# DLRM tower: the Gram of a tile in four blocks, with first-layer products of the preceding tile between them

## Chip, cores and metric

One core of one Trainium2 chip. The metric is the time of one execution in microseconds (us) on the device; the median of the runs counts.

## What is computed

A recommendation model's interaction layer and top tower, for 512 samples. Each sample has one dense vector and 26 rows gathered from tables, all of 128 numbers. All pairs of the 27 vectors are multiplied, and the 351 products and the dense vector (it enters the first layer twice) pass through three dense layers.

```python
e = stack([tbl_f[ids[:, f]] for f in range(26)], axis=1)     # 512 x 26 x 128
combined = concatenate([dense[:, None, :], e], axis=1)        # 512 x 27 x 128
pairs = einsum('bfd,bgd->bfg', combined, combined)[:, iu0, iu1]   # 351 per sample
h = concatenate([dense, pairs, dense], axis=1)                # 512 x 607
h = maximum(h @ W_top1 + b_top1, 0)                           # 512
h = maximum(h @ W_top2 + b_top2, 0)                           # 256
y = h @ W_top3                                                # 1
```

All is float32.

## The kernel before

The batch is cut into four tiles of 128 samples. `feat` holds, for every sample, the 27 vectors as columns ("classes"), some of them twice. Eight small tables (`ONE_HOT`) are not gathered: their rows come from products of the table with one-hot matrices (`hot_products`, lines 244 to 263, in chunks of 125 rows), for all four tiles at once, and ScalarE copies them into `feat` (`keep_class`). A ninth table (`LATE`) is done so for the last 256 samples alone; the other tables are gathered by GpSimd, row by row, with indirect DMAs (line 230), in five groups of up to four tables a tile. TensorE turns a group (`turn_rows`, line 273) into one half of `rows_ps`, and ScalarE copies it into `feat` (`keep_rows`, line 421), a group of four tables as 128x512. Tiles 0 and 1 have 18 gathered tables (the last group holds two), tiles 2 and 3 have 17 (the last group holds one). GpSimd's gathers of a group wait until the group of two tiles earlier has been turned (line 227).

For each tile then follow, in this order on TensorE:

- `gram_products` (line 286): 128 small products of a sample's vectors with themselves, which the profile shows as 256 matmuls, each with its weight load. They fill `gram_ps`. VectorE transposes it (line 530) and packs the pairs with three copies (line 545).
- `layer1_dense` (line 309): the dense part of the first layer, for three of its four quarters of 128 outputs; the fourth comes later (line 316).
- `turn_pairs` (line 298): three transposes of the packed pairs. VectorE copies them to `pairs_t` (line 552).
- `layer1_pairs` (line 319): the pairs' part of the first layer. ScalarE takes the relu of the even quarters (line 429), VectorE of the odd ones (line 555).
- `layer2` (line 334) with its relus (lines 435 and 506), and `layer3` (line 342), whose y ScalarE keeps (line 439).

The rows of the tile to come are turned between these steps. Which groups are turned where is written out by hand in `FILL`: ahead of the pairs, behind them, and behind the first layer. ScalarE and VectorE work through lists of steps that were written in the same order. A queue stands still while its next instruction waits.

A first-layer quarter takes two products for its dense part and six for its pairs in the profile's count, and layer 2 takes sixteen.

The quarters of the first layer share PSUM tiles with others (`h1_ps`): with `dense_ps`, with two stretches of `gram_ps`, and with `pairs_ps`. So a tile's Gram waits for the relus of the preceding tile (lines 280 to 282), and the first layer waits until VectorE has read the Gram (line 307).

SyncE issues the loads of tables and weights early on, and stores y at the end.

Of the kernel before, what the change touches and what calls it, by code (L numbers as in the profile page):

```python
# [13 lines left out]
BATCH, DIM = 512, 128  # L14
TABLES = 26
FEATURES = TABLES + 1
P = 128
# [35 lines left out]
FILL = [([], [1, 2], [3, 4])] + [([0, 1], [2, 3], [4])] * (TILES - 3) + [([0, 1], [2], [3, 4]), ([], [], [])]  # L53
# [27 lines left out]
def dlrm_tower_kernel(nc, dense, ids, hot_ids, tables, w_dense, w_pairs, b1, w2, b2, w3, out):  # L81
# [3 lines left out]
    with ExitStack() as ctx:  # L85
# [6 lines left out]
        def sem(name):  # L92
# [37 lines left out]
        pairs_ps = ps("pairs_ps", [P, 4, P])  # L130
        dense_ps = ps("dense_ps", [P, TILES, P])
        h2_ps = ps("h2_ps", [P, H2C, 4 * P])
        y_ps = h2_ps[0:1, 0, P:2 * P]

        h1_ps = [dense_ps[:, 0, :], gram_ps[:, 0:4, :].rearrange("p a b -> p (a b)"),
                 gram_ps[:, P // 8:P // 8 + 4, :].rearrange("p a b -> p (a b)"), pairs_ps[:, 0, :]]
        hot_ps = [h2_ps[:, 1, :], pairs_ps[:, :, :].rearrange("p a b -> p (a b)")]
# [98 lines left out]
        def _(pe):  # L236
            def turn_dense():
                pe.wait_ge(ident_ready, 1)
                pe.wait_ge(dense_in, 16)
                for t in range(TILES):  # L240
                    last = nc.tensor.transpose(dense_ps[:, t, :], dense_sb[:, t, :], ident[:, :])
                last.then_inc(dense_turned, 1)

            def hot_products(q):
                if q >= 2:
                    pe.wait_ge(hot_feat_ready, q)
                for k in range(chunks(q)):
# [28 lines left out]
            def gram_products(t):  # L276
                pe.wait_ge(feat_ready, (t + 1) * NG)
                if t == 0:
                    pe.wait_ge(hot_feat_ready, 1 + len(ONE_HOT))
                if t >= 1:  # L280
                    pe.wait_ge(h1_even, 2 * t)
                    pe.wait_ge(h1_odd, 2 * t)
                for i in range(P // 4):
# [5 lines left out]
                last.then_inc(gram_done, 1)  # L289

            def turn_pairs(t):
                pe.wait_ge(packed, t + 1)
                if t == 0:
                    pe.wait_ge(hot_feat_ready, 2 + len(ONE_HOT))
                else:
                    pe.wait_ge(h1_odd, 2 * t)
                for n in range(PAIR_TILES):
                    last = nc.tensor.transpose(pairs_ps[0:PAIR_ROWS, n, :],
# [3 lines left out]
            def layer1_dense(t):  # L302
                if t == 0:
                    pe.wait_ge(w1_in, 48)
                    pe.wait_ge(w1x_ready, 1)
                    pe.wait_ge(hot_feat_ready, 1)
                pe.wait_ge(gram_ready, t + 1)
                for m in range(H1C - 1):
                    nc.tensor.matmul(h1_ps[m], w1x[:, m * P:(m + 1) * P], feat[:, t * P:(t + 1) * P, 0],  # L309
                                     start=True, stop=False)  # L310

            def layer1_pairs(t):
                pe.wait_ge(pairs_ready, t + 1)
                for m in range(H1C):
                    if m == H1C - 1:
                        nc.tensor.matmul(h1_ps[m], w1x[:, m * P:(m + 1) * P], feat[:, t * P:(t + 1) * P, 0],
                                         start=True, stop=False)
                    for n in range(PAIR_TILES):
                        last = nc.tensor.matmul(h1_ps[m], w1p[:, n, m * P:(m + 1) * P], pairs_t[:, n, :],  # L319
                                                start=False, stop=n == PAIR_TILES - 1)  # L320
                    last.then_inc(h1_done, 1)

            def layer2(t, first=0, end=H1C):
                if t == 0:
                    pe.wait_ge(w2_in, 48)
                    pe.wait_ge(hot_feat_ready, 3 + len(ONE_HOT))
                if t >= 1 and first == 0:
# [264 lines left out]
```

## Time and profile before

| | |
|---|---|
| median of 3 runs | 125.4 us (124.86 to 126.2) |
| span of the profiled execution | 124.5 us |
| TensorE matmul / weight load | 94.9 us (76%) / 80.3 us (65%) |
| VectorE | 53.5 us (43%) |
| ScalarE | 66.2 us (53%) |
| GpSimd | 76.9 us (62%) |

The profile shows one execution, and its times count from the start of the span. A busy engine is not an engine at its peak, and matmuls overlap each other and the weight loads (PEld). "Issue" is time in which an engine waited for nothing that the profile shows. PEclk is the share of its full clock that TensorE was granted.

### The profile page before, as it was taken

To read this page: it belongs to the slowest core of one execution; us is meant where nothing else is said; L and a number is where in the kernel's file an instruction comes from. 1 tells how busy PE (TensorE), PEld (TensorE's weight loads), DVE (VectorE), ACT (ScalarE), POOL (GpSimd) and SP (SyncE) were. 2 spreads that over 40 slices of the span, in tenths; PEclk is the share of its full clock that TensorE was granted. 3 is DMA by queue.
4 is the path that set the end of the run, shared out by engine and by line. 5 is a ranking of instruction groups with operands and counts; after the bars stand their busy time and mean duration, and the time that the engine had idled before them with its cause. 6 is when DMAs were issued, how large, how long until landed. Compare 5 with 4: busy or idle time off the path is not lost.

```text
span 124.5 us, 3394 instructions
## 1 busy us (share of the span) xinstructions
PE 94.9 (76%) x1478; PEld 80.3 (65%) x1478; DVE 53.5 (43%) x116; ACT 66.2 (53%) x89; POOL 76.9 (62%) x77
## 2 busy tenths in 40 slices
PE   0009628908999898929994999969999799839992
PEld 0008417706888685817774999858997689739790
DVE  2048048193967799467059612105211612006211
ACT  4025070499999999799992255307721562301111
POOL 2888878787988778888788878787878720000000
PEclk9999995897799999995899999999999999985999
DMA  2899968558688699995431212121212110000000
GB/s 45 193 237 227 222 150 232 151 176 213 170 221 231 165 264 229 244 220 140 126 105 28 63 47 63 47 63 47 63 47 63 47 47 0 5 0 5 0 0 1
DMA packets 7618, 14.31 MB, mean 115 GB/s; under 512 B 2477, under 2 KB 3501, under 8 KB 7604
## 3 DMA queue, kind: packets, MB, share of 16 engines
q1 hardware_dynamic: 5364, 9.51, 30.3%
q0 software_dynamic: 2240, 4.59, 14.8%
q8 instruction: 11, 0.18, 0.6%
q14 instruction: 3, 0.02, 0.1%
HBM read 14.10 MB, written 0.00 MB: 113 GB/s over the span
## 4 chain that ended last, share of the span: by engine, by line
PE 39%; DMA 25%; ACT 16%; issue 10%; SPq 5%; DVE 3%; ACTq 0%
DMA table<-tbl 25%; PE gram_ps L286 11%; PE h_ps L334 6%; PE gram_ps L319 4%; ACT feat L408 4%; ACT feat L407 4%; PE rows_ps L273 3%; SPq L195 3%; PE gram_ps L309 3%; PE dense_ps L319 3%; ACT distance L395 2%; ACT feat L421 2%; PE pairs_ps L319 2%; ACT table_hi L383 2%; PE dense_ps L309 2%
## 5 line engine op out<-in xcount | busy, mean ns | idle before, releaser
L230 POOL DMA_INDIRECT rows<-tbl,ids_sb x70 | 76.2, 1088 | 22.7 <-issue 20.4
L498 DVE TENSOR_SCALAR hot<-hot_ids_sb,row_no 125x512 fp32r<-125x512 int32 (+1 forms) x68 | 27.0, 467 | 5.3 <-DMA hot_ids_sb<-hot_ids 5.3
L261 PE MATMUL h_ps<-hot,table_hi 125*128 125x512 f32 (+1 forms) x38 | 16.0, 429 | 13.3 <-DVE table_lo L488 9.2
L421 ACT COPY feat<-rows_ps 128x512 f32<-128x512 f32 (+2 forms) x20 | 19.8, 1047 | 7.5 <-PE rows_ps L273 7.4
L488 DVE TENSOR_TENSOR table_lo<-table,table_hi 125x1024 fp32r<-125x1024 f32 (+2 forms) x10 | 12.2, 1225 | 17.2 <-ACT table_hi L383 17.2
L383 ACT CAST table_hi<-table 125x1024 fp32r<-125x1024 f32 (+2 forms) x10 | 10.4, 1040 | 17.1 <-DMA table<-tbl 17.1
L261 PEld LDWEIGHTS h_ps<-hot,table_hi 125*128 125x128 f32 x38 | 8.3, 218 | 15.4 <-DVE table_lo L488 9.2
L286 PE MATMUL gram_ps<-feat 128*32 128x32 f32 x1024 | 13.1, 201 | 6.1 <-issue 4.8
L261 PE MATMUL pairs_ps<-hot,table_hi 125*128 125x512 f32 x30 | 14.1, 469 | 3.7 <-ACT feat L408 2.9
L286 PEld LDWEIGHTS gram_ps<-feat 128*32 128x32 f32 x1024 | 11.1, 111 | 8.3 <-issue 6.9
L262 PE MATMUL h_ps<-hot,table_lo 125*128 125x512 f32 (+1 forms) x38 | 15.2, 410 | 0.0
L262 PE MATMUL pairs_ps<-hot,table_lo 125*128 125x512 f32 x30 | 13.6, 453 | 0.0
L530 DVE STREAM_TRANSPOSE gram<-gram_ps 128x1024 f32<-128x1024 f32 x4 | 5.0, 1247 | 15.0 <-PE gram_ps L286 15.0
L273 PE MATMUL rows_ps<-ident,rows 128*128 128x128 f32 x70 | 10.2, 274 | 0.7 <-issue 0.7
L261 PEld LDWEIGHTS pairs_ps<-hot,table_hi 125*128 125x128 f32 x30 | 6.9, 229 | 5.8 <-ACT feat L408 3.4
L273 PEld LDWEIGHTS rows_ps<-ident,rows 128*128 128x128 f32 x70 | 8.2, 141 | 2.0 <-issue 1.3
L262 PEld LDWEIGHTS h_ps<-hot,table_lo 125*128 125x128 f32 x38 | 8.3, 219 | 1.4
L334 PE MATMUL h_ps<-h,w_sb 128*128 128x128 f32 x64 | 9.0, 296 | 0.0
L395 ACT ACTIVATE distance<-hot_ids_sb,minus_row_no 125x512 f32<-125x512 int32 x12 | 8.7, 721 | 0.1
L334 PEld LDWEIGHTS h_ps<-h,w_sb 128*128 128x128 f32 x64 | 8.4, 209 | 0.1
L408 ACT COPY feat<-h_ps 128x512 f32<-128x512 f32 (+1 forms) x5 | 5.5, 1094 | 4.6 <-PE h_ps L262 4.6
L401 ACT ACTIVATE act_hot<-distance 125x512 fp32r<-125x512 f32 x12 | 7.6, 632 | 0.4
(52 smaller groups left out, 103.0 us busy)
## 6 DMA issues: line engine op xcount, KB each, us to landing
hot_ids_sb<-hot_ids SPq DMA_DIRECT2D x9, 250.0 KB
table<-tbl SPq DMA_DIRECT2D x4, 560.0 KB
table<-tbl SPq DMA_DIRECT2D x4, 448.0 KB
rows<-tbl,ids_sb POOLq DMA_INDIRECT x70, 6.3
w1p<-w_pairs SPq DMA_DIRECT2D x1, 702.0 KB
w1d<-w_dense SPq DMA_DIRECT2D x1, 512.0 KB
w_sb<-w SPq DMA_DIRECT2D x1, 512.0 KB
table<-tbl SPq DMA_DIRECT2D x2, 224.0 KB
```

The lines of the kernel that those rows point to most:

```text
L230: nc.gpsimd.indirect_dma_start(rows[:, t % 2, c - GATHER0, :], None, tables[f - 1], bass.IndirectOffsetOnAxis(ap=ids_sb[:, t, f - 1:f], ax ...
L261: nc.tensor.matmul(rows_t, table_hi[:, q % 3, k, :], moving, start=k == 0, stop=False)
L262: nc.tensor.matmul(rows_t, table_lo[:, q % 2, k, :], moving, start=False, stop=k == chunks(q) - 1).then_inc(hot_used, 1)
L273: last = nc.tensor.transpose(rows_ps[:, n % 2, s, :], rows[:, t % 2, c - GATHER0, :], ident[:, :])
L286: last = nc.tensor.matmul(gram_ps[32 * j:32 * j + STAT, i, 0:MOVING], feat[:, b, STAT0:STAT0 + STAT], feat[:, b, 0:MOVING], start=True, st ...
L319: last = nc.tensor.matmul(h1_ps[m], w1p[:, n, m * P:(m + 1) * P], pairs_t[:, n, :], start=False, stop=n == PAIR_TILES - 1)
L334: last = nc.tensor.matmul(h2_ps[:, m, 0:P], w2_sb[:, k, m * P:(m + 1) * P], h1[:, k, :], start=k == 0, stop=k == H1C - 1)
L383: nc.scalar.copy(table_hi[:, q % 3, first:end, :], table[:, q % 3, first:end, :]).then_inc(hi_ready, 1)
L395: nc.scalar.activation(distance[:, :], hot_ids_sb[:, q, :], ACT.Abs, bias=minus_row_no[:, counts.index(chunks(q)), k:k + 1]).then_inc(dist ...
L421: nc.scalar.copy(own[:, :, c0:c0 + k].rearrange("d b s -> d s b"), rows_ps[:, n % 2, 0:k, :]).then_inc(feat_ready, 1)
L488: nc.vector.tensor_tensor(table_lo[:, q % 2, first:end, :], table[:, q % 3, first:end, :], table_hi[:, q % 3, first:end, :], ALU.subtract) ...
L498: nc.vector.tensor_scalar(hot[:, n % HOT_RING, samples(q)], hot_ids_sb[:, q, samples(q)], row_no[:, counts.index(chunks(q)), k:k + 1], Non ...
```

## The change

- The Gram is cut into four blocks of 8 of its 32 steps (`GRAM_BLOCKS`), 64 matmuls each in the profile's count.
- In tile 0, the late table's one-hot products go between the blocks (`LATE_BLOCKS`). The Gram waits for `hot_feat_ready` 10 instead of 9.
- In tiles 1 and 2, the blocks have the four first-layer quarters of the preceding tile between them. Then follow the preceding tile's layer 2, rows of the next tile, the pairs of this tile, the preceding tile's layer 3, and the rest of the rows.
- Before the last tile's Gram, all layers of tile 2 are finished. That Gram stays in one piece.
- The PSUM tiles are dealt anew: quarters of the first layer lie in `left_ps` and `right_ps`, two to a bank, and the transposes of the pairs have `turn_ps`.
- Layer 2 computes one half of its outputs after the other instead of both in turn, and signals each.
- The lists of ScalarE and VectorE follow the new order.

```diff
-FILL = [([], [1, 2], [3, 4])] + [([0, 1], [2, 3], [4])] * (TILES - 3) + [([0, 1], [2], [3, 4]), ([], [], [])]
+FILL = [([1, 2, 3, 4], []), ([0, 1, 2], [3, 4]), ([0, 1], [])]
+LAST_FILL = [[2], [3], [4]]
+GRAM_BLOCKS = [(0, 8), (8, 16), (16, 24), (24, 32)]
+LATE_BLOCKS = [(0, 3), (3, 6), (6, 8), (8, 10)]
...
+        left_ps = ps("left_ps", [P, 4, P])
+        right_ps = ps("right_ps", [P, 4, P])
+        turn_ps = ps("turn_ps", [P, 4, P])
+        out_ps = ps("out_ps", [P, 4, P])
+        h1_turns = [left_ps[:, 0, :], right_ps[:, 0, :], left_ps[:, 1, :], right_ps[:, 1, :]]
+        h1_last = [left_ps[:, 0, :], right_ps[:, 0, :], rows_ps[:, 0, 0, :], rows_ps[:, 1, 0, :]]
+        h2_ps = [out_ps[:, 0, :], left_ps[:, 2, :]]
...
-            def gram_products(t):
-                pe.wait_ge(feat_ready, (t + 1) * NG)
-                if t == 0:
-                    pe.wait_ge(hot_feat_ready, 1 + len(ONE_HOT))
-                if t >= 1:
-                    pe.wait_ge(h1_even, 2 * t)
-                    pe.wait_ge(h1_odd, 2 * t)
-                for i in range(P // 4):
+            def gram_products(t, first=0, end=P // 4):
+                if first == 0:
+                    pe.wait_ge(feat_ready, (t + 1) * NG)
+                    if t == 0:
+                        pe.wait_ge(hot_feat_ready, 2 + len(ONE_HOT))
+                    if t >= 1:
+                        pe.wait_ge(gram_ready, t)
+                for i in range(first, end):
...
+            def layer1_dense(t, m):
+                if t == 0 and m == 0:
...
+                    pe.wait_ge(hot_feat_ready, 3 + len(ONE_HOT))
+                if t >= 1 and m == 0:
+                    pe.wait_ge(h2_odd, t)
+                if t >= 1 and m == 1:
+                    pe.wait_ge(h1_odd, 2 * t)
+                if t < TILES - 1 and m >= 2:
+                    pe.wait_ge(h1_odd if m % 2 else h1_even, 2 * t + 1)
+                if t == TILES - 1 and m == 2:
+                    pe.wait_ge(feat_ready, TILES * NG)
...
+            for (first, end), (k0, k1) in zip(GRAM_BLOCKS, LATE_BLOCKS):
+                gram_products(0, first, end)
+                hot_products(len(HOT) - 1, k0, k1)
+            turn_rows(1, FILL[0][0])
+            turn_pairs(0)
+            turn_rows(1, FILL[0][1])
+            for t in range(1, TILES - 1):
+                gram_products(t, *GRAM_BLOCKS[0])
+                layer1(t - 1, 0)
+                gram_products(t, *GRAM_BLOCKS[1])
+                layer1(t - 1, 1)
+                gram_products(t, *GRAM_BLOCKS[2])
+                layer1(t - 1, 2)
+                layer1(t - 1, 3)
+                gram_products(t, *GRAM_BLOCKS[3])
+                layer2(t - 1)
+                turn_rows(t + 1, FILL[t][0])
                 turn_pairs(t)
+                layer3(t - 1)
+                turn_rows(t + 1, FILL[t][1])
+            t = TILES - 1
+            for m in range(H1C):
+                layer1(t - 1, m)
+            turn_rows(t, LAST_FILL[0])
+            layer2(t - 1)
+            turn_rows(t, LAST_FILL[1])
+            layer3(t - 1)
+            turn_rows(t, LAST_FILL[2])
+            gram_products(t)
+            for m in range(H1C):
+                layer1_dense(t, m)
+            turn_pairs(t)
+            for m in range(H1C):
+                layer1_pairs(t, m)
+            layer2(t)
+            layer3(t)
...
         @block.scalar
...
+            keep_class(LATE_CLASS, hot_ps[q % 2], LATE_FROM, BATCH)
+            keep_rows(1, FILL[0][0] + FILL[0][1])
+            for t in range(1, TILES - 1):
+                relu1_even(t - 1)
+                relu2_even(t - 1)
+                keep_rows(t + 1, FILL[t][0])
+                keep_y(t - 1)
+                keep_rows(t + 1, FILL[t][1])
+            t = TILES - 1
+            relu1_even(t - 1)
+            keep_rows(t, LAST_FILL[0])
+            relu2_even(t - 1)
+            keep_rows(t, LAST_FILL[1])
+            keep_y(t - 1)
+            keep_rows(t, LAST_FILL[2])
+            relu1_even(t)
+            relu2_even(t)
+            keep_y(t)
...
         @block.vector
...
+            pack(0)
+            keep_pairs(0)
+            for t in range(1, TILES - 1):
+                relu1_odd(t - 1)
+                pack(t)
+                relu2_odd(t - 1)
+                keep_pairs(t)
+            t = TILES - 1
+            relu1_odd(t - 1)
+            relu2_odd(t - 1)
+            pack(t)
+            keep_pairs(t)
+            relu1_odd(t)
+            relu2_odd(t)
```

## Rows read from the trace of the kernel before

**Rows 1.** The page: busy us, share and instructions by engine; instruction packets, MB, share.

```profile
PE 94.9 (76%) x1478; PEld 80.3 (65%) x1478; DVE 53.5 (43%) x116; ACT 66.2 (53%) x89; POOL 76.9 (62%) x77
...
q8 instruction: 11, 0.18, 0.6%
```

**Rows 2.** The chain of waits in order of time: start us, us, what.

```profile
65.41 1.70 issue
...
82.33 0.89 issue
...
105.53 1.37 ACT feat L421 x2
...
108.83 2.19 issue
...
111.92 2.01 PE h_ps L334 x8
...
116.34 0.94 PE dense_ps L319 x6
```

**Rows 3.** DMA in 108 to 111.5 us: 40 slices' busy tenths; packets, MB, share.

```profile
DMA  0008000000000000000000000000000000000000
...
q8 instruction: 1, 0.02, 2.2%
```

**Rows 4.** The timeline, four Grams: start us, us, engine, line, operation, tiles, shape, count, idle before.

```profile
63.07 2.34 PE L286 MATMUL gram_ps<-feat 128*32 128x32 f32 x178
...
78.86 3.47 PE L286 MATMUL gram_ps<-feat 128*32 128x32 f32 x216
...
93.21 3.70 PE L286 MATMUL gram_ps<-feat 128*32 128x32 f32 x255
...
106.95 1.88 PE L286 MATMUL gram_ps<-feat 128*32 128x32 f32 x199 [0.45 <-ACT feat L421]
```

**Rows 5.** The chain of waits, products of tile 0.

```profile
68.47 0.12 PE h_ps L261
...
70.61 0.49 PE dense_ps L309 x2
...
72.41 0.87 PE rows_ps L273 x8
...
75.82 0.67 PE pairs_ps L319 x6
...
77.14 1.79 PE h_ps L334 x16
```

**Rows 6.** The timeline: transposes, ScalarE's copies, and GpSimd's last gather.

```profile
63.88 0.98 ACT L408 COPY feat<-pairs_ps 128x384 f32<-128x384 f32 x1
...
76.96 1.60 ACT L421 COPY feat<-rows_ps 128x512 f32<-128x512 f32 x2 [1.23 <-PE rows_ps L273]
...
84.09 1.09 PE L273 MATMUL rows_ps<-ident,rows 128*128 128x128 f32 x8
84.20 0.25 ACT L439 COPY y_sb<-h_ps 1x128 f32<-1x128 f32 x1 [4.80 <-PE h_ps L342]
...
84.78 2.09 ACT L421 COPY feat<-rows_ps 128x512 f32<-128x512 f32 x2 [0.33 <-PE rows_ps L273]
...
99.39 0.94 POOL L230 DMA_INDIRECT rows<-tbl,ids_sb  x1 [0.30 <-PE rows_ps L273]
```

**Rows 7.** The timeline, VectorE: one-hots of the late table, packing, copy of the pairs.

```profile
65.73 2.79 DVE L498 TENSOR_SCALAR hot<-hot_ids_sb,row_no 125x256 fp32r<-125x256 int32 x9
...
83.97 1.25 DVE L530 STREAM_TRANSPOSE gram<-gram_ps 128x1024 f32<-128x1024 f32 x1 [4.58 <-PE gram_ps L286]
...
85.25 0.65 DVE L545 COPY pairs<-gram 128x135 f32<-128x135 f32 x3
...
115.73 0.56 DVE L552 COPY pairs_t<-pairs_ps 117x384 f32<-117x384 f32 x1 [1.41 <-PE pairs_ps L298]
```

**Rows 8.** Busy us by stretch, PE PEld DVE ACT POOL (instructions); PEclk, DMA share, GB/s.

```profile
107.79:111.20 3.41, 1.22 (x145) 1.11 (x135) 0.00 (x0) 0.00 (x0) 0.00 (x0) 1.00 0.02 5
111.20:114.61 3.41, 3.41 (x69) 3.35 (x59) 2.23 (x5) 0.37 (x1) 0.00 (x0) 0.50 0.02 5
```

More of the change, by code:

```diff
@@ L240, in turn_dense, with hot_products @@
                 for t in range(TILES):
-                    last = nc.tensor.transpose(dense_ps[:, t, :], dense_sb[:, t, :], ident[:, :])
+                    last = nc.tensor.transpose(turn_ps[:, t, :], dense_sb[:, t, :], ident[:, :])
                 last.then_inc(dense_turned, 1)
-            def hot_products(q):
-                if q >= 2:
+            def hot_products(q, first=0, end=None):
+                end = chunks(q) if end is None else end
+                if q >= 2 and first == 0:
                     pe.wait_ge(hot_feat_ready, q)
-                for k in range(chunks(q)):
+                for k in range(first, end):
                     if k == 0:
@@ L288, in gram_products @@
                                                 start=True, stop=True)
-                last.then_inc(gram_done, 1)
+                if end == P // 4:
+                    last.then_inc(gram_done, 1)
             def turn_pairs(t):
                 pe.wait_ge(packed, t + 1)
[L293 to L296, printed above, removed]
+                if t >= 1:
+                    pe.wait_ge(pairs_ready, t)
@@ L305, in layer1_dense @@
                     pe.wait_ge(w1x_ready, 1)
[L306 to L321, printed above, removed]
@@ new lines, in layer1_dense, with layer1_pairs @@
+                nc.tensor.matmul(h1_ps(t)[m], w1x[:, m * P:(m + 1) * P], feat[:, t * P:(t + 1) * P, 0],
+                                 start=True, stop=False)
+            def layer1_pairs(t, m):
+                if m == 0:
+                    pe.wait_ge(pairs_ready, t + 1)
+                for n in range(PAIR_TILES):
+                    last = nc.tensor.matmul(h1_ps(t)[m], w1p[:, n, m * P:(m + 1) * P], pairs_t[:, n, :],
+                                            start=False, stop=n == PAIR_TILES - 1)
+                last.then_inc(h1_done, 1)
@@ L335, in layer2 @@
                                                 start=k == 0, stop=k == H1C - 1)
-                if end == H1C:
                     last.then_inc(h2_done, 1)
@@ L526, in _, with pack @@
                 make_hot(q, 0, dve_chunks(q))
-            for t in range(TILES):
+            def pack(t):
                 dve.wait_ge(gram_done, t + 1)
```

97 lines of the change are left out of this document (28 added, 69 removed).

## Prediction

> **What bounds the kernel now.** I read the page first, then the chain of waits in order of time, then the timeline from 62 us on, because the diff leaves what runs before the first Gram as it is. The page says that no engine is full [rows 1]: TensorE is busy 76% of the span, ScalarE 53%. So what counts is where TensorE waits. From 63.07 us on the chain is almost all TensorE work, with gaps called "issue" inside the Grams: 1.70, 0.89 and 2.19 us [rows 2]. ScalarE bounds it once, in 1.37 us of copies ahead of the last Gram.
>
> What are the gaps? In 108 to 111.5 us the core moves one packet: 0.02 MB of instructions at 108.3 us [rows 3]; TensorE, stopped since 108.83, goes on at 111.02 [rows 2]. The page counts 11 such packets for TensorE's 1478 + 1478 instructions, 0.18 MB [rows 1], so one holds about 256 (2956 / 11.5, an estimate). The last Gram ran 199 of its 256 matmuls (each with a weight load) in 1.88 us, 9.4 ns each, before it stopped [rows 4]. I read this as instruction supply: a block is asked for when the one ahead of it is entered. Entry lies 128 matmuls before the stop, at 107.6 us; the next block is usable at 111.02, 3.4 us later. A Gram that eats 256 instructions in 1.2 to 2 us must stop once.
>
> The Trainium skill (Runtime: NRT & Kernel Launch, "Instruction fetch mechanics") has blocks of 256 instructions too, but calls a crossing mostly hidden. The trace disagrees, with 2.19 us. By the page, spreading the Gram would save no stop.
>
> **The change, priced part by part.** All prices are at full clock. A Gram block of 64 matmuls costs 0.91 us by tile 2's Gram (255 in 3.70, small gaps included), 1.04 by tile 1's (216 in 3.47), 0.60 by the last Gram's 9.4 ns [rows 4]. I take 0.91, the middle one: gathers run beside the blocks as they did there. One quarter of layer 1 is 0.49 + 0.67 = 1.16, layer 2 is 1.79, a group of four transposes 0.44 (eight in 0.87), so the pairs' three 0.33, and layer 3's four products 0.44 at the same 0.11 each [rows 5]. On ScalarE a row group costs 1.04 (two in 2.09), one of two tables 0.6 (1.60 for a four and a two), one of a single table 0.33 (1.37 less 1.04 [rows 2]), y 0.26 (0.25 and a hand-off); the first copy starts 0.69 after its transposes start [rows 6]. VectorE packs in 1.90 (1.25 + 0.65) [rows 7].
>
> *Tile 0.* The first Gram now waits for `hot_feat_ready` 10, not 9: for the 128x384 copy that ends at 64.86 [rows 6]. Start 64.9, 1.8 later than 63.07. Its first block (13.1 ns each, 0.84 [rows 4]) ends at 65.74. Late products 0 to 2 wait for VectorE's one-hots, which come every 0.31 from 65.73 on [rows 7]: 66.97. Three more blocks (2.52) and seven late chunks at 0.24 (two products of 0.12 [rows 5], 1.67) give 71.16; before, they ended at 70.61. The stop of 1.70 goes: its block is asked for about 65.5 and reached about 69.0.
>
> Next come all four groups of tile 1, and on TensorE only the pairs behind them. `rows_ps` has two halves, so the third group waits for the copy of the first. ScalarE starts at 71.16 + 0.69 = 71.85 (the late class is copied by then), and 3 x 1.04 + 0.6 end at 75.57. Gram 1 starts at 75.62. It started at 78.86 [rows 4], but 4.64 of layer 1 and 1.79 of layer 2 lay ahead of it and are now owed.
>
> *Loop of tile 1.* Four blocks and four quarters: 3.64 + 4.64 = 8.28, to 83.90. A block and a quarter eat 144 instructions in 2.07, so 256 take about 3.7, over the 3.4 needed: the stop of 0.89 goes. Layer 2 to 85.69, and here the gain is spent: only now are tile 2's rows turned. ScalarE's copies, which before lay beside layer 1, stand in one line: first copy 85.69 + 0.69 = 86.38, four groups 4.16, y 0.26, the single table 0.33 = 91.13. Gram 2 waits for them: 91.18. TensorE itself has 8.28 + 1.79 + 1.32 + 0.33 + 0.44 + 0.55 = 12.71, so it idles 2.85. The loop takes 15.56; before, Gram 1 to Gram 2 took 14.35 [rows 4].
>
> *Loop of tile 2 and what follows.* Gram 2 with layer 1 to 99.46, layer 2 101.25, two groups 102.13, pairs 102.46, layer 3 102.90; all TensorE. Then tile 2's own layer 1, with no Gram to lie beside: 107.54; group 2 107.98, layer 2 109.77, group 3 110.21. ScalarE copies group 3 from 110.46 to 111.50, then y 111.76, then group 4 112.09. Gram 3 starts at 112.14; it was 106.95 [rows 4], with half of layer 2 and a layer 3 still owed. Gathers don't set this: the last is issued at 99.39 [rows 6]. GpSimd's queue waits for the transposes of two tiles earlier. Those of tile 1 end by 74.2 in the new order, and tile 3's 17 gathers begin near 79.4 (16 steps of 0.94 + 0.30 back from 99.39), so nothing in it moves. SyncE's loads lie ahead of all this, its one store behind.
>
> *Last tile.* The Gram is in one piece, behind a wait. It has two block boundaries as before and keeps 4.97 (106.95 to 111.92, stop included): 117.11. Four dense products (1.96) cover the packing: 119.07. Pairs 0.33, their copy and hand-offs 0.63 (an estimate: 0.56 [rows 7] and a little on each side), 120.03. Before, 8.14 lay between this point (116.34 [rows 2]) and the end of the span; 0.49 of it was a dense product that now lies ahead, and layer 2 by halves lets ScalarE's relu start early, for which I take off 0.2. So 7.45: span **127.5**, 3.0 over 124.5.
>
> Edits that I cost at nothing: the new waits of quarters 2 and 3 for a relu in the same bank are covered by a Gram block and a quarter or, in tile 2's layers, by one quarter of 1.16; without that cover they cost some 0.4 each (an estimate: a copy of one table, 0.33, and a hand-off). The moved PSUM tiles change no instruction's shape.
>
> The profiled execution has a span of 124.5; the median of the runs is 125.4. I add the same 0.9: 128.4 us.
>
> **Rivals.**
>
> *The copies hide after all* (faster). Then TensorE alone sets the pace: 71.16 + 1.53 + 0.33 = 73.05 for Gram 1, + 12.71 = 85.76 for Gram 2, + 19.58 = 105.34 for Gram 3, + 15.34 = 120.7, or 121.6 us. It decides once 3.0 of the 6.8 us that I count as idle (2.6, 2.85 and 1.4 ahead of the three Grams) are covered, that is if a group's copy cost about 0.7 instead of 1.04 (some nine copies stand in these lines). For it: ScalarE is only half busy. Against: two copies took 2.09 where they stood in a row, and the code puts them behind layer 2. Chance 0.10.
>
> *The last Gram's stop goes* (same). If TensorE's idle time ahead of the Gram lets the block come early, 2.2 goes: 125.3, 126.2 us. Against: a block seems to be asked for on entry, and entry lies behind the wait. Chance 0.09.
>
> *Blocks run at 9.4 ns.* The quarters would hide the small gaps in the Gram: 0.60 for 0.91. But 576 instructions at 3.4 us per 256 hold a loop's first part at 7.65, so 0.6 a loop: 1.2 less, 127.2 us. Chance 0.12.
>
> *The clock falls in the new gaps.* After 1.22 us of work in 3.41 the granted clock fell from 1.00, which is 2.4 GHz, to 0.50, 1.2 GHz [rows 8]. Ahead of Gram 1 TensorE would work about 1.0 of 3.4, ahead of Gram 2 about 1.4. At 0.50 eight products of layer 2 took 2.01, 0.25 each against 0.11 [rows 2, 5], so a fallen stretch, which holds about one quarter's six products and a block, costs about 0.9: 129.3 us for one, 130.2 for two. Chance 0.14. The Trainium skill (TensorE: Matmul & The Clock Gate, "HAM oscillation — how this bites in real kernels") warns of waits between bursts in this way; in this trace one such wait was paid for.
>
> *The stops stay.* If they belong to the Gram whatever lies between its blocks, the 0.89 of tile 1 comes back: 129.3 us. Chance 0.05.
>
> **How the numbers follow.** My forecast has 0.50: 128.4 us; its own range, by block prices of 0.60 (1.2 less) to 1.04 (8 x 0.13 = 1.0 more), is 127.2 to 129.4. A measurement of this kernel can tell about 1% from no change: 124.1 to 126.7. Copies hidden, and a little of the second rival, give faster 0.12; the rest of that one and the lower edge of mine give same 0.16; slower 0.72. The range 125.3 to 130.3 leaves out the hidden copies below, and fallen stretches with dear blocks above.
>
> **What would show it.** Right: Gram 0 starts near 64.9; Gram 1 near 75.6, with copies out of `rows_ps` back to back ahead of it; no issue gap over 0.5 us in Grams 1 and 2; TensorE idle for some 1.6 us ahead of Gram 2, until such a copy ends; Gram 3 near 112, with a stop of about 2.2. Wrong: Gram 2 ahead of 89.5, or Gram 3 ahead of 108, or a last Gram without a stop. The weakest step is that ScalarE's copies line up behind layer 2.

## Result and profile after

The changed kernel takes 131.68 us (median; 130.37 to 133.18), the kernel before 125.8 (124.86 to 126.65): 1.0464 times as long (95% interval 1.034 to 1.0587). Here and below, ratios with an interval go by the executions near the fastest of each kernel and medians by all of them, so that a ratio need not be the quotient of two medians. The forecast said slower, 128.4, with a range up to 130.3. The sign was right; the size was 3.3 us short and outside the range.

The profiled execution of the changed kernel took 130.37 us, with a span of 128.6. Its page, in the order of [rows 1], and PEclk (tenths of full clock, 40 slices of 3.2 us):

```profile
span 128.6 us, 3389 instructions
...
PE 98.2 (76%) x1478; PEld 81.9 (64%) x1478; DVE 53.4 (42%) x116; ACT 65.1 (51%) x89; POOL 77.3 (60%) x77
...
PEclk9999975699999999999657976999999999999999
```

TensorE runs the same 1478 matmuls as before, and its 3.3 us more are a higher price for them: a lower mean clock (0.934, before 0.945) and, as shown below, dearer first products behind a Gram block. How much is which was not separated. The start of each Gram in four traces, and the stretches between them (e5 and e11 are the same changed kernel in later runs):

| us | Gram 0 starts | 0 to 1 | 1 to 2 | 2 to 3 | 3 to end | 0 to end |
|---|---|---|---|---|---|---|
| before [rows 4] | 63.07 | 15.79 | 14.35 | 13.74 | 17.53 | 61.4 |
| forecast | 64.9 | 10.72 | 15.56 | 20.96 | 15.36 | 62.6 |
| after | 62.35 | 13.28 | 16.45 | 21.01 | 15.47 | 66.2 |
| e5 | 64.19 | 12.59 | 16.14 | 20.75 | 18.6 | 68.1 |
| e11 | 65.08 | 12.29 | 16.22 | 20.74 | 15.33 | 64.6 |

From Gram 2 on, after keeps to the forecast within 0.15 us a stage. The surplus lies ahead: 2.56 between Grams 0 and 1, 0.89 between Grams 1 and 2. The chain of waits of after shows what stands there (start us, us, what; for before see [rows 2] and [rows 5]):

```profile
65.77 1.02 PE gram_ps L299 x64
...
67.31 0.21 PE left_ps L275
...
69.59 0.12 PE left_ps L275
...
71.53 0.66 ACT feat L441
72.20 3.38 ACT feat L454 x4
...
75.63 1.11 PE gram_ps L299 x60
...
77.50 1.28 PE left_ps L334 x6
...
80.30 0.67 PE right_ps L334 x6
80.97 0.69 PE gram_ps L299 x51
81.66 0.66 PE left_ps L327 x2
82.32 0.67 PE left_ps L334 x6
82.99 0.49 PE right_ps L327 x2
...
90.66 1.37 ACT feat L454 x2
...
92.08 0.78 PE gram_ps L299 x51
...
112.75 0.29 ACT feat L454
...
113.09 1.80 PE gram_ps L299 x121
114.89 2.18 issue
```

Read it in two passes. First, the copies: Gram 1 waits for four copies in a row, Grams 2 and 3 each for ScalarE's last copy, as forecast. Second, equal work at unequal price: a late product 0.21 and then 0.12, the pairs' six products of a quarter 1.28 and then 0.67. The windows of after say why (busy us of PE, PEld, DVE, ACT, POOL, with instructions; PEclk, DMA share, GB/s; [rows 8] has the same view of before):

```profile
58.68:62.09 3.41, 0.27 (x3) 0.03 (x1) 0.44 (x1) 3.41 (x7) 2.60 (x3) 1.00 0.46 130
62.09:65.50 3.41, 2.43 (x70) 2.33 (x70) 3.41 (x9) 1.23 (x3) 2.69 (x3) 0.50 0.24 64
65.50:68.92 3.42, 3.42 (x118) 2.93 (x120) 0.94 (x3) 0.00 (x0) 2.50 (x4) 0.50 0.16 42
...
72.33:75.75 3.42, 1.53 (x23) 1.11 (x26) 1.01 (x4) 3.24 (x4) 2.79 (x3) 1.00 0.21 58
75.75:79.16 3.41, 3.41 (x104) 3.12 (x105) 0.00 (x0) 0.28 (x1) 2.50 (x4) 0.50 0.23 59
```

TensorE stood almost still (0.27 us of 3.41) while ScalarE copied ahead of Gram 0; then it was granted 0.50, which is 1.2 GHz, for 6.8 us. Ahead of Gram 1 it worked 1.53 of 3.42, and 0.50 came again for 3.4. The forecast had the second of these waits as a place for a fall. It did not have the first, which is the longer one, though its own first step (Gram 0 now waits for one more copy) lengthened it:

```profile
61.26 0.95 ACT L441 COPY feat<-right_ps 128x384 f32<-128x384 f32 x1
...
62.35 1.08 PE L299 MATMUL gram_ps<-feat 128*32 128x32 f32 x64 [3.40 <-ACT feat L441]
```

(The timeline of after: start us, us, engine, line, operation, and in brackets the idle time before.) TensorE idled 3.40 us until that copy had ended.

### The profile page after: what moved, and what is told of

It reads as the page before. It is cut to its first block, busy times and chain, and to the rows that moved or that the text cites. A ratio compares the mean times of both kernels' runs of the same rounds, so it can differ in the third digit from the quotient of the medians.

```text
span 128.6 us, 3389 instructions
## 1 busy us (share of the span) xinstructions
PE 98.2 (76%) x1478; PEld 81.9 (64%) x1478; DVE 53.4 (42%) x116; ACT 65.1 (51%) x89; POOL 77.3 (60%) x77
## 4 chain that ended last, share of the span: by engine, by line
PE 40%; DMA 26%; ACT 17%; issue 7%; SPq 6%; DVE 3%; ACTq 0%; DVEq 0%
DMA b_sb<-b 15%; DMA table<-tbl 11%; PE gram_ps L299 9%; ACT feat L454 7%; PE left_ps L334 4%; PE right_ps L334 4%; ACT feat L441 4%; PE left_ps L327 4%; ACT feat L440 4%; SPq L207 3%; PE out_ps L351 3%; PE right_ps L327 3%; PE left_ps L351 3%; PE rows_ps L286 3%; DVE table_lo L524 2%
## 5 line engine op out<-in xcount | busy, mean ns | idle before, releaser
L274 PE MATMUL left_ps<-hot,table_hi 125*128 125x512 f32 (+1 forms) x38 | 17.1, 452 | 12.2 <-DVE table_lo L524 8.8
L299 PE MATMUL gram_ps<-feat 128*32 128x32 f32 x1024 | 13.6, 210 | 8.3 <-ACT feat L441 3.4
L274 PEld LDWEIGHTS left_ps<-hot,table_hi 125*128 125x128 f32 x38 | 8.9, 233 | 14.7 <-DVE table_lo L524 8.8
L274 PE MATMUL right_ps<-hot,table_hi 125*128 125x512 f32 x30 | 13.9, 462 | 3.8 <-ACT feat L441 2.7
L275 PE MATMUL left_ps<-hot,table_lo 125*128 125x512 f32 (+1 forms) x38 | 16.0, 424 | 0.0
L462 ACT ACTIVATE h<-left_ps,b_sb 128x128 f32<-128x128 f32 x7 | 2.6, 367 | 24.5 <-PE left_ps L334 24.5
L275 PE MATMUL right_ps<-hot,table_lo 125*128 125x512 f32 x30 | 13.4, 447 | 0.0
L592 DVE TENSOR_SCALAR h<-right_ps,b_sb 128x128 f32<-128x128 f32 x7 | 2.5, 351 | 23.5 <-PE right_ps L334 23.5
L286 PE MATMUL rows_ps<-ident,rows 128*128 128x128 f32 x70 | 10.5, 276 | 2.1 <-ACT feat L454 2.1
L274 PEld LDWEIGHTS right_ps<-hot,table_hi 125*128 125x128 f32 x30 | 6.6, 220 | 5.9 <-ACT feat L441 3.2
L275 PEld LDWEIGHTS left_ps<-hot,table_lo 125*128 125x128 f32 x38 | 9.0, 236 | 1.4
L441 ACT COPY feat<-left_ps 128x512 f32<-128x512 f32 (+1 forms) x5 | 5.5, 1094 | 8.2 <-PE left_ps L275 8.2
```

What stands on the lines that cost most here:

```text
L274: nc.tensor.matmul(rows_t, table_hi[:, q % 3, k, :], moving, start=k == 0, stop=False)
L275: nc.tensor.matmul(rows_t, table_lo[:, q % 2, k, :], moving, start=False, stop=k == chunks(q) - 1).then_inc(hot_used, 1)
L286: last = nc.tensor.transpose(rows_ps[:, n % 2, s, :], rows[:, t % 2, c - GATHER0, :], ident[:, :])
L299: last = nc.tensor.matmul(gram_ps[32 * j:32 * j + STAT, i, 0:MOVING], feat[:, b, STAT0:STAT0 + STAT], feat[:, b, 0:MOVING], start=True, st ...
L441: nc.scalar.copy(feat[:, lo:hi, c], src[:, lo:hi]).then_inc(hot_feat_ready, 1)
```

## Experiments

The theory: the order of the row copies costs what was forecast, and what exceeds the forecast is the clock that falls behind the waits ahead of Grams 0 and 1. Rivals: the new wait of Gram 0 itself is the cause; the blocks bring nothing or hurt. Each run has the kernel before on its own chip beside it.

### The new wait of Gram 0: e1_wait9

```diff
                     if t == 0:
-                        pe.wait_ge(hot_feat_ready, 2 + len(ONE_HOT))
+                        pe.wait_ge(hot_feat_ready, 1 + len(ONE_HOT))
...
             def turn_pairs(t):
                 pe.wait_ge(packed, t + 1)
+                if t == 0:
+                    pe.wait_ge(hot_feat_ready, 2 + len(ONE_HOT))
```

> The changed kernel, with one part undone: the first Gram waits for `hot_feat_ready` 9 again, and the wait for 10 moves to the pairs of tile 0. Theory A (ScalarE's copies in a line set the start of each Gram): Gram 1 starts when ScalarE has copied tile 1's rows, behind the late products, so an earlier Gram 0 is worth what it brings the late products forward; VectorE's one-hots hold those, so at most some 0.9 us, and Gram 0 starts 1.3 to 1.8 us earlier. Theory C (the excess over the forecast is the slow clock behind TensorE's wait ahead of Gram 0): the wait falls from 3.4 to about 1.6 us, the clock stays at 1.00 in Gram 0, and 2 to 3 us go.

Measured: 131.27 us (130.71 to 132.63), 1.0328 [1.0153, 1.0503] of before. Its timeline:

```profile
60.92 0.77 PE L299 MATMUL gram_ps<-feat 128*32 128x32 f32 x64 [1.68 <-ACT feat L443]
...
63.95 2.78 DVE L536 TENSOR_SCALAR hot<-hot_ids_sb,row_no 125x256 fp32r<-125x256 int32 x9
64.45 0.55 PE L274 MATMUL left_ps<-hot,table_hi 125*128 125x256 f32 x1 [2.76 <-DVE hot L536]
```

Gram 0 does start earlier, at 60.92, and TensorE then waits 2.76 us for VectorE's one-hots of the late table, which come when they came anyway. Gram 1 starts at 75.94, against 75.63. The wait was moved and not removed, and the granted clock was 0.50 from 62.9 to 69.7 all the same. Gram 0's wait by itself is not the cause; late one-hots stand right behind it.

This trace shows one thing more. Ahead of Gram 2 TensorE waits for a copy for 1.28 us, as in after, and here the clock fell behind that wait:

```profile
90.25:93.65 3.40, 2.12 (x73) 1.65 (x71) 0.00 (x0) 1.52 (x4) 2.72 (x3) 1.00 0.25 63
93.65:97.05 3.40, 3.40 (x76) 3.10 (x75) 0.00 (x0) 0.37 (x1) 2.56 (x3) 0.50 0.22 57
```

Gram 2 to 3 took 22.42 us here and 21.01 in after, where the clock stayed at 1.00 behind the same wait.

### The clock held by unused products: e2, e9, e12, with e5 and e11 beside them

All of these leave the work as it is and add products whose result nobody reads, in the places where TensorE waits. e2 fills the waits ahead of Grams 0 and 1:

```diff
+            for _ in range(3):
+                busy(512)
             for (first, end), (k0, k1) in zip(GRAM_BLOCKS, LATE_BLOCKS):
...
-            turn_rows(1, FILL[0][0])
+            turn_rows(1, [1, 2])
+            busy(512)
+            turn_rows(1, [3, 4])
             turn_pairs(0)
+            busy(256)
```

> The changed kernel with extra products into a PSUM tile that nobody reads at that time: three of 512 columns ahead of the first Gram's wait, one of 512 between the row groups of tile 1 and one of 256 behind the pairs of tile 0. They compute nothing that is used. Theory C (slow clock): granted clock 1.00 from 62 to 79 us, Gram 0 to Gram 1 takes 10.7 instead of 13.3 us, and the time falls by 2.5 to 3.3. Theory A alone: no gain, and up to 0.9 us more. Instruction supply by blocks of 256: the five products are 20 instructions more, so the last Gram's stop comes 10 matmuls earlier, after about 179 of 256 instead of 189, and still lasts about 2.2 us; if the stop belongs to the Gram and not to the count of instructions, it stays at 189.

Measured: 131.09 us (127.38 to 132.81), 1.0346 [1.0176, 1.0516]. Its profiled execution took 127.38 us, span 125.6. Its windows, in the stretches of after's:

```profile
58.68:62.09 3.41, 3.07 (x11) 1.28 (x9) 0.75 (x2) 3.41 (x6) 2.76 (x3) 1.00 0.46 130
62.09:65.50 3.41, 2.41 (x134) 2.15 (x134) 3.41 (x8) 1.44 (x3) 2.84 (x2) 1.00 0.19 47
75.75:79.16 3.41, 3.25 (x138) 2.90 (x139) 0.35 (x1) 0.37 (x1) 2.76 (x3) 1.00 0.23 61
```

With TensorE busy ahead of Gram 0 the clock stays at 1.00, and 134 Gram matmuls and products run between 62.09 and 65.50, where 70 ran in after. Gram 0 to the end takes 63.0 us, 0.4 more than forecast. But the median is no better than after's: other executions of e2 are 131 to 133 us long, and I have no trace of them. So the waits were filled throughout, on two chips: e9_busy_all and e12_busy_all_5 are one kernel, e2 and these lines (`busy_gram` writes into `gram_ps` once VectorE has read it):

```diff
-                turn_rows(t + 1, FILL[t][0])
+                turn_rows(t + 1, FILL[t][0][:2])
+                if t == 1:
+                    busy_gram(t)
+                turn_rows(t + 1, FILL[t][0][2:])
                 turn_pairs(t)
                 layer3(t - 1)
                 turn_rows(t + 1, FILL[t][1])
+                if t == 1:
+                    busy_gram(t)
+                    busy_gram(t)
...
             turn_rows(t, LAST_FILL[2])
+            busy_gram(t - 1)
             gram_products(t)
```

e5_after_again and e11_after_5 are the changed kernel without an edit.

> The changed kernel with products that are not used for anything in every wait that its trace shows: three ahead of the first Gram, two in tile 0's rows (as in the earlier run), one between tile 2's second and third row group, two ahead of Gram 2 and one ahead of Gram 3, 0.86 us each at full clock. Only waits are filled, no order is changed. Theory C (the excess over the forecast is the falling clock): the mean granted clock of the executions rises from 0.91 to 0.95 to 0.95 or more, and the median from 131.7 to 132.4 towards 129.3 us. If the excess has another cause: median as the changed kernel's, or up to 1 us more.

> The changed kernel once more, unaltered, beside the next three on one chip. Theory C (slow clock) says that its executions differ by where the granted clock falls: the sum at full clock is a span of about 125.3 to 127.5 us by the start of the first Gram (62.4 to 64.9), and each stretch at 0.50 behind 62 us adds 0.8 to 2.5. So a profile with the clock at 1.00 from 62 us on has Gram 0 to the end in about 62.6 us, and one with falls has 64 to 67.

> The changed kernel, beside the same kernel with its waits filled, on one chip and in more executions than before. Theory C (clock): its trace shows one or more stretches at 0.50 behind 62 us, and from Gram 0 to the end 64 us or more; median 131.5 to 132.5. Rival D (the start): the excess over the forecast lies ahead of Gram 0, which then starts later than 64.9 in the trace, and the rest takes 62.6 to 63.5.

> The changed kernel with its waits filled by products that are not used for anything. Theory C: no stretch at 0.50 between Gram 0 and the last Gram in the trace, 62.6 to 63.5 us from Gram 0 to the end, and the median 1.5 us or more below the changed kernel's beside it. Rival D: the median within 1 us of it.

| | median us (range, executions) | ratio to before | Gram 0 to end in the trace |
|---|---|---|---|
| e5, changed kernel | 132.36 (130.21 to 134.15, 4) | 1.0501 [1.0406, 1.0596] | 68.1 |
| e11, changed kernel | 131.55 (130.68 to 133.64, 6) | 1.0457 [1.0343, 1.0571] | 64.6 |
| e9, all waits filled | 131.19 (130.01 to 133.15, 6) | 1.0438 [1.0335, 1.054] | 62.9 |
| e12, the same, on e11's chip | 130.71 (127.92 to 134.73, 6) | 1.0227 [1.009, 1.0364] | 63.75 |

The traces agree with the theory. The windows around Gram 0 of e11 (first two lines) and of e12:

```profile
62.90:66.30 3.40, 0.90 (x66) 0.67 (x64) 2.42 (x4) 3.16 (x5) 2.79 (x3) 1.00 0.29 76
66.30:69.70 3.40, 3.31 (x73) 3.06 (x74) 2.38 (x8) 0.00 (x0) 2.49 (x4) 0.50 0.16 43
```

```profile
61.00:64.40 3.40, 2.58 (x69) 1.24 (x67) 1.94 (x2) 3.37 (x7) 2.72 (x3) 1.00 0.32 89
64.40:67.80 3.40, 2.95 (x116) 2.49 (x107) 2.86 (x10) 0.37 (x1) 2.79 (x3) 1.00 0.18 43
```

In the three traces with filled waits no stretch behind Gram 0 was granted 0.50, and Gram 0 to the end took 62.9 to 63.75 us against 62.6 forecast; in the three without, 64.6 to 68.1. The expectations' other explanation, a late start, falls: Gram 0 of the changed kernel started at 62.35, 64.19 and 65.08 us, 64.9 in the forecast. But the medians bear the theory out only in part. They are 130.7 to 131.2 against 131.6 to 132.4; on e11's chip filling brought 0.84 where 1.5 or more was expected. By the ratios it brought more there (1.0457 to 1.0227, intervals that just overlap), but e9's 1.0438, on another chip, shows little. The mean granted clock that each execution lists shows more. With two levels, 2 x (1 - mean) x time is what it spent at 0.50 (after's profiled one: 2 x 0.066 x 130.4 = 17.2 us). Median time by that figure, number of executions in brackets; before's are those of e1's, e5's, e9's and e11's chips:

| us at 0.50, about | before | changed (after, e5, e11) | changed and filled (e2, e9, e12) |
|---|---|---|---|
| 3.4 | 124.4 (5) | | |
| 6.8 | 125.7 (8) | | 128.3 (5) |
| 10.2 | 126.4 (14) | 131.5 (1) | 131.1 (2) |
| 13.6 | 127.4 (10) | 131.0 (5) | 131.1 (5) |
| 17 | 127.8 (7) | 130.5 (4) | 133.6 (4) |
| 20 and more | 130.8 (1) | 133.7 (4) | |

Three readings. Every kernel here has such stretches, the one before too, most often 10 us of them; the changed one has some 7 more, the filled one some 3. Two stretches more (6.8 us) go with 1.7 us more in the kernel before (127.4 against 125.7). And at the same figure the changed kernel is 2.7 to 5.1 us slower than before, the filled one 2.6 to 5.8. The forecast's 3.0 lies at the low end of both. The rows scatter (before's eight executions at 6.8 us took 124.07 to 128.99), and some hold one execution or two.

### The copies that line up: e3 and e4

e3_rows_early turns the rows of the next tile among the Gram blocks again, so that ScalarE's copies lie beside layer 1; e4_late_rows does the opposite to the kernel before, which keeps its Grams in one piece.

```diff
+EARLY = [None, ([0], [1], [2], [3, 4]), ([], [0], [], [1])]
...
                 gram_products(0, first, end)
+                turn_rows(1, [1 + GRAM_BLOCKS.index((first, end))])
...
                 layer1(t - 1, 0)
+                turn_rows(t + 1, EARLY[t][0])
                 gram_products(t, *GRAM_BLOCKS[1])
                 layer1(t - 1, 1)
+                turn_rows(t + 1, EARLY[t][1])
                 gram_products(t, *GRAM_BLOCKS[2])
...
                 gram_products(t, *GRAM_BLOCKS[3])
                 layer2(t - 1)
-                turn_rows(t + 1, FILL[t][0])
+                turn_rows(t + 1, EARLY[t][3])
```

> The changed kernel with the rows of the next tile turned among the Gram blocks and first-layer quarters instead of behind layer 2 (in tile 0: behind each block), and ScalarE's copies in that order. Theory A: Gram 1 starts 2.5 us earlier, Gram 1 to Gram 2 falls from 16.4 to about 13, Gram 2 to Gram 3 from 21.0 to about 19.7: 6 to 7 us in all, 124 us or less. Rival (TensorE's own work, not the copies, is the bound): at most 1 us.

Measured: 128.44 us (125.17 to 130.23, ten executions), 1.0077 [0.9911, 1.0244]: most of the loss is back, though not the 6 to 7 us that I expected. Gram 1 to 2 takes 13.98 us instead of 16.45, Gram 0 to 1 10.97 instead of 13.28. Two lines of its timeline qualify it:

```profile
79.08 0.25 PE L300 MATMUL gram_ps<-feat 128*32 128x32 f32 x3 [0.55 <-issue]
81.13 1.13 ACT L456 COPY feat<-rows_ps 128x512 f32<-128x512 f32 x1 [2.14 <-PE rows_ps L287]
```

ScalarE now waits for TensorE (2.14 us), and a stop of 0.55 is back inside Gram 1. Gram 2 to 3 took 21.1, where I expected 19.7: the last groups are still copied in a line behind layer 2. Gram 0 still waits 3.38 us in this trace, and the clock falls behind that wait and behind the last Gram's stop.

```diff
-FILL = [([], [1, 2], [3, 4])] + [([0, 1], [2, 3], [4])] * (TILES - 3) + [([0, 1], [2], [3, 4]), ([], [], [])]
+FILL = [([], [], [1, 2, 3, 4])] + [([], [], [0, 1, 2, 3, 4])] * (TILES - 2) + [([], [], [])]
```

> The kernel before with one part of the change alone: all rows of the next tile are turned in one place, between layer 1 and layer 2. Theory A: the Gram behind waits for five copies in a line, of which layer 2's 1.8 us is covered, so 2 us in tile 0 and 3 to 4 in tiles 1 and 2, less what the instruction stops give back: 6 to 9 us slower than before. Rival (copies hide behind TensorE anyway): under 1 us.

Measured: 137.78 us (135.53 to 142.95), against 127.25 for before on that chip: 10.5 more, where 6 to 9 were expected. Its timeline, ahead of Grams 1 and 2:

```profile
79.86 3.53 ACT L421 COPY feat<-rows_ps 128x512 f32<-128x512 f32 x4 [1.23 <-PE rows_ps L273]
84.20 3.18 PE L286 MATMUL gram_ps<-feat 128*32 128x32 f32 x216
100.31 4.26 ACT L421 COPY feat<-rows_ps 128x512 f32<-128x512 f32 x5 [1.83 <-PE rows_ps L273]
```

Gram 1 to 2 went from 14.35 to 21.5 us. Rows turned last cost that much with no Gram cut at all; the profiled execution's mean clock, 0.878, is the lowest seen, so part of that execution's length is the clock behind these waits. It is the smaller part: the fastest of the four executions, with about 10 us at 0.50 (mean clock 0.962), took 135.53, and the kernel before with as much of it took 126.4 (table above).

### The stops: e6_one_piece

The Grams of tiles 1 and 2 in one piece, the four quarters behind; the rest as changed.

```diff
-                gram_products(t, *GRAM_BLOCKS[0])
-                layer1(t - 1, 0)
...
-                layer1(t - 1, 3)
-                gram_products(t, *GRAM_BLOCKS[3])
+                gram_products(t)
+                for m in range(H1C):
+                    layer1(t - 1, m)
```

> The changed kernel with the Grams of tiles 1 and 2 in one piece again, the four first-layer quarters behind each; all else as changed. Instruction supply: Gram 1 stops once for about 1 us near matmul 138, Gram 2 once for 1.5 to 2.2 us near matmul 189, and since ScalarE's copies hang on the layer 2 behind, all of it shows: Gram 1 to Gram 2 and Gram 2 to Gram 3 grow by 1 and 1.5 to 2.2 us, and the time by 2.5 to 3.2. If spreading the Gram saves no stops: no stop over 0.5 us in either, and no change.

Measured: 136.58 us (134.38 to 137.71), 1.0883 [1.0744, 1.1022]: 4.2 more than e5 on the same chip, where 2.5 to 3.2 were expected. Its timeline:

```profile
77.80 2.19 PE L299 MATMUL gram_ps<-feat 128*32 128x32 f32 x138 [0.63 <-ACT feat L449]
81.77 1.88 PE L299 MATMUL gram_ps<-feat 128*32 128x32 f32 x118 [1.78 <-issue]
...
96.00 2.64 PE L299 MATMUL gram_ps<-feat 128*32 128x32 f32 x189 [1.28 <-ACT feat L449]
100.46 0.78 PE L299 MATMUL gram_ps<-feat 128*32 128x32 f32 x67 [1.82 <-issue]
```

Both Grams stop, for 1.78 and 1.82 us (before, Gram 1 stopped for 0.89 and Gram 2 not at all), behind matmuls 138 and 189, where a count of TensorE's instructions in blocks of 256 puts them. The added products of e2 and e9 test the same count at the last Gram, which stops behind 189 of its 256 matmuls in after:

```profile
110.31 1.71 PE L299 MATMUL gram_ps<-feat 128*32 128x32 f32 x179 [0.80 <-ACT feat L463]
114.01 0.87 PE L299 MATMUL gram_ps<-feat 128*32 128x32 f32 x77 [1.99 <-issue]
```

```profile
113.16 1.65 PE L299 MATMUL gram_ps<-feat 128*32 128x32 f32 x171
116.72 0.93 PE L299 MATMUL gram_ps<-feat 128*32 128x32 f32 x85 [1.92 <-issue]
```

Five unused products ahead of it (e2, first fence) move the stop from 189 to 179, nine (e9) to 171. The pages count 3389 instructions in after, 3409 in e2 and 3425 in e9, so a product takes four, as many as two Gram matmuls with their weight loads: 2 x 5 = 10 and 2 x 9 = 18 matmuls earlier. So the stop belongs to a place in the instruction stream. Blocks of 256 instructions are also what the Trainium skill has (Runtime: NRT & Kernel Launch, "Instruction fetch mechanics"), and these runs agree; the Trainium skill calls a crossing mostly hidden, and the 1.78 to 2.18 us of these rows disagree.

### A version that beats both: e7, e8, e10

e7_best joins e3 and e1, moves VectorE's sum for `w1x` behind the late one-hots, and takes layer 3 ahead of the last rows; e8_best_busy adds two unused products ahead of Gram 0.

```diff
-LATE_BLOCKS = [(0, 3), (3, 6), (6, 8), (8, 10)]
+LATE_BLOCKS = [(0, 2), (2, 4), (4, 6), (6, 10)]
...
             layer2(t - 1)
-            turn_rows(t, LAST_FILL[1])
             layer3(t - 1)
+            turn_rows(t, LAST_FILL[1])
             turn_rows(t, LAST_FILL[2])
```

> The changed kernel with what theory A asks for: rows of the next tile turned and copied among the blocks, the first Gram's wait at 9 again, VectorE's sum of the two dense weight parts moved behind the late table's one-hots (so that the late products don't wait), layer 3 of tile 2 ahead of the last row groups. Theory A: Gram 0 to Gram 1 about 10, Gram 1 to Gram 2 13 to 13.5, Gram 3 set by the last gather (issued near 100, landed near 103) at 104.5 to 107; span 119.5 to 122.5, faster than the kernel before by 2 to 4%. Rival (TensorE's work is the bound, or the clock gives it back): no faster than before.

> The same with two products of 512 columns, not used for anything, ahead of the first Gram's wait. Theory C: the granted clock does not fall behind that wait, so tile 0 takes 1 to 2 us less in executions where it fell, and nothing in others; at most 0.5 us more where the wait is short.

Measured: e7 125.32 us (123.66 to 128.54), 1.0037 [0.9953, 1.012]; e8 126.61 (124.08 to 130.81), 1.0023 [0.9926, 1.0119]. Neither gains on before, where 2 to 4% were expected of e7, and the two products of e8 show no gain either. Gram 0 to 1 fell to 9.07 us in e7, but Gram 2 to 3 rose to 22.16; the timeline of e7 ahead of the last Gram:

```profile
107.86 1.36 ACT L458 COPY feat<-rows_ps 128x512 f32<-128x512 f32 x2 [0.33 <-PE rows_ps L287]
109.27 1.80 PE L300 MATMUL gram_ps<-feat 128*32 128x32 f32 x188 [1.34 <-ACT feat L458]
```

My own edit had put the last rows behind layer 3, where nothing covers their copies. e10_best2 turns them ahead of tile 2's layer 2, and each tile's pairs behind the next Gram's first block:

```diff
             for t in range(1, TILES - 1):
                 gram_products(t, *GRAM_BLOCKS[0])
+                turn_pairs(t - 1)
+                if t >= 2:
+                    layer3(t - 2)
...
+            turn_rows(t, LAST_FILL[1] + LAST_FILL[2])
             layer2(t - 1)
-            turn_rows(t, LAST_FILL[1])
-            layer3(t - 1)
-            turn_rows(t, LAST_FILL[2])
             gram_products(t)
             for m in range(H1C):
                 layer1_dense(t, m)
             turn_pairs(t)
+            layer3(t - 1)
```

> The reordered kernel once more: pairs of a tile are turned behind the next Gram's first block, rows of the last tile ahead of layer 2 of tile 2, layer 3 of tile 2 in the wait for the last pairs; the rest as in the reordered kernel of the earlier run. Theory A (what is lost is lost in waits for ScalarE and VectorE between Grams): Gram 0 to Gram 1 about 8.3 (was 9.1), Gram 1 to Gram 2 13 to 13.5 (14.0), Gram 2 to Gram 3 about 20 (22.1); from Gram 0 to the end 57 against the 61 to 61.5 of before and of the earlier reordering, that is 121 to 124 us, faster than the kernel before by 2 to 4%. Rival: the last gathers (issued near 100, landed near 103) or TensorE's own work hold it at 124 or more.

Measured: 122.32 us (121.58 to 124.75), 0.9757 [0.968, 0.9833]: faster than both. Its timeline (span 119.7 us):

```profile
102.09 1.36 ACT L460 COPY feat<-rows_ps 128x512 f32<-128x512 f32 x2 [1.23 <-PE rows_ps L287]
...
103.95 1.83 PE L300 MATMUL gram_ps<-feat 128*32 128x32 f32 x192
107.84 0.80 PE L300 MATMUL gram_ps<-feat 128*32 128x32 f32 x64 [2.06 <-issue]
```

The copies now end beside layer 2, the last Gram waits for nothing ahead of it, and Gram 0 to the end takes 58.7 us, against 61.4 before and 66.2 in the changed kernel. So the blocks can be had without loss once the copies have cover. What they alone bring in this order is not shown: no run has it with its Grams in one piece. The last Gram's stop of 2.06 is all that is left of the stops of 1 us and more.

## Why the prediction was right in sign and short in size

**Right.** *Copies line up behind layer 2* (called the weakest step): Gram 1 to 2 was to take 15.56, with Gram 2 waiting for a copy. It took 15.57 to 15.98 in the three traces with the clock held (in e9 and e12 with unused products in that wait; Gram 0 to 1, forecast 10.72, took 10.65 to 11.10); e3 removes most of it, and e4 brings it about in the kernel before. *The last Gram's stop stays:* 2.18 us, 2.2 forecast. *Tile 2 and last tile:* 20.96 and 15.36 forecast, 21.01 and 15.47 measured. So two rivals fall: the copies do not hide, and the last stop does not go.

**Right in part.** *The stops of 1.70 and 0.89 go.* In after, no gap over 0.5 us is left in Grams 0 to 2, and e6 shows what they cost in one piece. But in after Gram 1 fell under the low clock and used up its instructions more slowly (3.09 us for the first block and quarter, not 2.02). In e11, at full clock there, a stop stands between its second and third block (chain of waits):

```profile
80.57 0.66 issue
81.23 0.40 PE right_ps L327
```

e5 has one of 0.46 in the same place, e1 one of 0.19. My 3.7 us for 256 instructions were too little above the 3.4 needed: of the 0.89 that *the stops stay* would have left, 0.19 to 0.66 came back. That, and not the clock, is most of what e5 and e11 lose between Grams 1 and 2 (16.14 and 16.22, forecast 15.56).

**Right by cancelling.** Gram 1 started at 75.63 (75.62 forecast), but Gram 0 had started 2.5 us earlier than forecast, and the low clock ate that. A block and a quarter at full clock took 0.69 + 1.33 (gram 81.0 to 82.99 in the chain of after), forecast 0.91 + 1.16: *blocks run at 9.4 ns* was nearer for the block (10.8 ns each), and the quarter's two dense products behind a block take 0.66, against 0.49 behind another quarter. The sum was right by 0.05. Smaller slips in it: 255 in 3.70 gives 0.93 and 216 in 3.47 gives 1.03 a block, not 0.91 and 1.04; and 2956 over the page's 11 packets is 269, so that the 256 rest on e2, e6 and e9.

**Wrong, first: the term around the span.** I took the median less the span, 0.9, for what lies around it. In every execution of after, time less span is about 1.8 us (130.37 and 128.6; 133.18 and 131.4), and in the 45 executions of before in the table it is 1.76 to 3.23. So the profiled execution of before, span 124.5, took some 126.2 us or more: the slowest of those shown then, and not the median. The same sum should have read 127.5 + 1.8 = 129.3, inside its range but 0.9 nearer.

**Wrong, second: "all prices are at full clock", with the fall as a rival at 0.14.** [rows 8] had shown what happens behind a wait. I looked for waits only ahead of Grams 1 and 2, and priced a fall at one stretch of 0.9. The wait ahead of Gram 0, which the first step of my sum sets and whose idle time I did not work out, was 3.40 us; 6.8 us at 0.50 followed, and another 3.4 behind Gram 1's copies. In e5 and e11 the wait ahead of Gram 0 was 2.03 and 2.04 us, with 3.4 at 0.50 behind each. That much the trace of before would have given, where TensorE's last work ahead of Gram 0 ends at 62.93 (timeline):

```profile
62.33 0.60 PE L273 MATMUL rows_ps<-ident,rows 128*128 128x128 f32 x4
```

With Gram 0 at 64.9, my sum held a wait of 2.0 us there. The added copy is only a part of the wait (in e1, without that copy, it was 1.68). e5 fell behind the last Gram's stop as well (0.50 from 120.4 to 127.3 us; 18.6 us where the sum has 15.36), as before did [rows 8]. In the trace of after, from Gram 0 to the end this makes 66.2 against 62.6; with the waits filled, 62.9 to 63.75. That warning is the Trainium skill's too (TensorE: Matmul & The Clock Gate, "HAM oscillation — how this bites in real kernels"), and I had set it aside because "in this trace one such wait was paid for"; the after trace agrees with it at two of its waits. Of the two waits that the rival named, one fell: ahead of Gram 2 the clock stayed at 1.00 in all three traces of the changed kernel, and fell in e1's, behind the same wait. Whether a wait of this length is paid for differs from trace to trace.

**Wrong, third: the sum was set against one execution.** The sum took the differences to a trace of before that itself had a low stretch behind its last Gram [rows 8]. Its execution, mean clock 0.945, belongs to the row of 13.6 us at 0.50. From Gram 0 on, the forecast then gave the changed kernel none: a median has as much of it as such a kernel usually has, here about 17 us in all, 10 of them from Gram 0 on in after's trace.

**What stays open.** Of the 3.3 us missed, 0.9 is the term around the span. For the other 2.4 the traces show the clock at work (3.6 us over the sum in after's), but filling the waits brought the median down by only 0.8 (131.55 to 130.71, side by side on one chip), within the scatter. Filled executions with 6.8 us at 0.50 took 127.38 to 130.73 us, about the 129.3 of the corrected sum, and four of these five are faster than any of the changed kernel's 14 (130.21 at best); others, as short of the clock as the unfilled kernel, took up to 134.7. They are slower than the unfilled kernel with as much time at 0.50 (133.6 and 130.5 at 17 us), so the unused products may cost time themselves, which no run separates. Where those executions lose it was not seen: the filled kernels' three traces, each of an execution in the faster half of its run, have low stretches only ahead of Gram 0, in work that the change does not touch, and the start of Gram 0 varied from 61 to 65 us in all kernels.

## What to carry to other kernels

When a change moves work behind a wait, list every place where TensorE will stand idle, the first one too, and price what runs behind each at the lower clock: the sum at full clock came out at 62.6 us from Gram 0 on, and 64.6 to 68.1 were measured. Cutting a burst into blocks buys its instruction stops back only if whatever stood beside the work now between the blocks (here ScalarE's copies) gets cover of its own: with the same blocks the changed kernel takes 4.6% longer than before, the one with its rows turned earlier (e3) 0.8%, and the one with pairs, layer 3 and the sum for `w1x` moved too (e10) 2.4% less. And take what lies around a span from an execution whose time and span are both known, not from a median.

## What the runs showed of the hardware

- An idle wait of 3.40 us ahead of Gram 0 was followed by 6.8 us at 0.50 with TensorE busy 2.43 of 3.41 us and then throughout; a late product cost 0.21 us there and 0.12 afterwards. The wait of 1.28 us ahead of Gram 2 was followed by 3.4 us at 0.50 in e1 and by none in after, e5 and e11.
- The place of an instruction stop can be moved at will: five products added far ahead of the last Gram moved it by ten matmuls, nine by eighteen, and its length was 1.9 to 2.3 us (2.18 without, 1.99 with five, 1.92 and, in e12, 2.33 with nine). Among the blocks of Gram 1 a stop took 0.66, 0.46 and 0.19 us at full clock (e11, e5, e1); in after, at 0.50, there was none.
- In the kernel before, executions with more time at 0.50 are longer, by about 0.9 us for 3.4 us of it (124.4, 125.7, 126.4, 127.4, 127.8 us).
- The first two dense products behind a Gram block took 0.66 us, and 0.49 behind other products of their shape (chain of after, 81.66 and 82.99 us).
